# A gated cross-attention block and its feed-forward network: the first pair's products in fp32, and other orders of the engines' queues

### Which function is being tuned?

```python
# x, ctx: (16, 128, 256); 8 heads, so H = 16 groups of 8 rows
x = x + tanh(g_xattn) * mixer(layernorm(x), k, bias, ctx, ctx)
x = x + tanh(g_ffn)   * ffn(layernorm(x))

def mixer(v, k, bias, x1, x2):          # per group of 8 rows i, j
    kv = v[i] * x2[j]                   # over the length l
    y = causal_conv(kv, k) + kv * bias
    return sum over i of y[i, j] * x1[i]

def ffn(x):                             # 256 -> 704 -> 256
    h = silu(x @ gate_w.T * gate_s) * (x @ up_w.T * up_s)
    return h @ down_w.T * down_s
```

### What does the change do?

The first pair's gate and up products use the loaded weights `wgu` and a plain copy `xT_first` of the turned tiles, its second product the scaled `wd` and `h`, all in fp32; the other pairs go on with parts. The parts of gate and up weights that the second pair needs are made between the end of step 3 and step 6, and those of the down weights in steps 4 to 6 in two halves. Scaling the down weights comes earlier. From step 4 on, both second normalizations of a pair stand in the even step; tiles are turned ahead of the scores' second wave in odd steps, and after `mix` in even ones; `sum_skip` stands ahead of `mix` in even steps. The semaphore counts follow. The diff is cut to its core.

```diff
             def xT_high(h):
                 act.wait_ge(xT_done, h + 1)
+                if h < 2:
+                    nc.scalar.activation(xT_first[:, :, h * P:(h + 1) * P],
+                                         turn_ps[:, 0:L].rearrange("p (c n) -> p c n", c=KC), ACT.Copy
+                                         ).then_inc(xT_first_ready, 1)
+                    return
...
             def gate_up_chunk(dest, pair, at, w):
                 for c in range(KC):
+                    if pair == 0:
+                        last = nc.tensor.matmul(dest, wgu[:, c, at:at + w], xT_first[:, c, :], start=(c == 0),
+                                                stop=(c == KC - 1))
+                        continue
...
-                if pair == 0 and u < len(PORTIONS):
+                if pair == 2 and u < len(PORTIONS):
                     pe.wait_ge(wgu_lo_ready, u + 1)
...
                 if 0 in part:
                     pe.wait_ge(h_ready, units(pair, NU - 1 + s))
-                    pe.wait_ge(h_lo_ready, pair // 2 * SPLIT + SPLIT)
-                    if pair == 0:
-                        pe.wait_ge(wd_lo_ready, 1)
+                    if has_split_down(pair):
+                        pe.wait_ge(h_lo_ready, parts(pair, SPLIT))
+                        pe.wait_ge(wd_lo_ready, 2)
+                    else:
                         pe.wait_ge(wd_scaled, FULL)
...
                 for u in part:
-                    if u < SPLIT:
+                    if u < SPLIT and has_split_down(pair):
                         split_product(...)
                         continue
...
             # GpSimd, step 3
             mask_quarter(3, 0)
             inverse_std1(4)
+            scale_down(0)
             mask_quarter(3, 1)
             v_low(4)
             skip_terms(4)
+            scale_down(1)
             mask_quarter(3, 2)
             add_skip(3)
-            h_low(0, 0)
+            scale_down(2)
             c_low(5)
-            h_low(0, 1)
+            scale_down(3)
...
-            scale_down(0)
-            scale_down(1)
+            scale_down(4)
...
             # VectorE: taken out of steps 1 to 3
-            gate_up_low(0)
...
-            xT_low(0)
...
-            xT_low(1)
...
-            gate_up_low(1)
...
-            gate_up_low(2)
...
-            gate_up_low(3)
             statistics1(5)
             statistics2(2)
+            gate_up_low(0)
...
             # ScalarE, even steps (b is not None)
                     silu(b, 3)
-                take_quarter(k, 0)
-                if b is not None:
-                    h_high(b, 2)
+                    take_quarter(k, 0)
+                    if has_split_down(b):
+                        h_high(b, 2)
+                    center2(k - 2)
+                    normalize2(k - 2)
+                    if has_split_down(b):
+                        h_high(b, 3)
+                    take_quarter(k, 1)
+                    times_bias(upcoming(k - 1))
+                    spread_cT(k)
                     xT_high(k - 2)
...
                     v_high(upcoming(k))
+                    center2(k - 1)
+                    normalize2(k - 1)
+                    times_bias(upcoming(k))
...
             # ScalarE, the end of odd steps
                     v_high(upcoming(k))
-                center2(k - 1)
-                if a is not None:
-                    silu(a, 2)
-                normalize2(k - 1)
-                times_bias(upcoming(k))
...
             # TensorE
+                if b is not None:
+                    sum_skip(k)
                 mix(k - 1, 0)
-                if b is not None or k == 3:
+                if b is None and k >= 3:
                     turn_x(k - 2)
                 scores(k, 1)
                 mix(k - 1, 1)
-                sum_skip(k)
-                if b is not None:
+                if b is None:
+                    sum_skip(k)
+                else:
+                    turn_x(k - 2)
                     unit(b, 4)
-                elif k == 3:
+                if k == 3:
                     unit(a, 0)
-                elif k > 3:
-                    turn_x(k - 2)
                 scores(k, 2)
```

More of the change, by code:

```diff
@@ L60, in units, with has_split_down, parts @@
     return pair // 2 * NU + done
+def has_split_down(pair):
+    return pair is not None and pair > 0
+def parts(pair, done):
+    return (pair // 2 - 1) * SPLIT + done
 def landed(h):
@@ L130, in flamingo @@
         xT_lo = sb("xT_lo", [P, 2, KC, TOK], F32R)
+        xT_first = sb("xT_first", [P, KC, TOK])
         gate = sb("gate", [P, 2, TOK])
@@ L183, in flamingo @@
         mix_done, x1_ready = sem("mix_done"), sem("x1_ready")
-        xn_ready, xT_done, xT_hi_ready, xT_lo_ready = (
-            sem("xn_ready"), sem("xT_done"), sem("xT_hi_ready"), sem("xT_lo_ready"))
+        xn_ready, xT_done, xT_first_ready, xT_hi_ready, xT_lo_ready = (
+            sem("xn_ready"), sem("xT_done"), sem("xT_first_ready"), sem("xT_hi_ready"), sem("xT_lo_ready"))
         unit_done, silu_ready = sem("unit_done"), sem("silu_ready")
@@ L383, in h_low @@
             def h_low(pair, u):
-                pool.wait_ge(h_hi_ready, pair // 2 * SPLIT + u + 1)
+                pool.wait_ge(h_hi_ready, parts(pair, u + 1))
                 nc.gpsimd.tensor_tensor(h_lo[:, u, :], h_all[:, u, :], h_hi[:, u, :].bitcast(F32), ALU.subtract
@@ L420, in _ @@
             c_low(4)
+            inverse_std2(0)
             mask_quarter(2, 1)
-            inverse_std2(0)
             skip_terms(3)
+            add_skip(2)
+            mask_quarter(2, 2)
             inverse_std2(1)
-            mask_quarter(2, 2)
-            add_skip(2)
             mask_quarter(3, 0)
             inverse_std1(4)
+            scale_down(0)
             mask_quarter(3, 1)
@@ L447, in _ @@
                 if k == 4:
-                    scale_down(2)
-                    scale_down(3)
+                    scale_down(5)
+                if has_split_down(b):
+                    h_low(b, 2)
                 if b is not None:
-                    h_low(b, 2)
                     skip_terms(k + 1)
@@ L455, in _ @@
                 mask_quarter(k, 1)
+                if has_split_down(b):
+                    h_low(b, 3)
                 if b is not None:
-                    h_low(b, 3)
                     inverse_std1(upcoming(k))
-                    if k == 4:
-                        scale_down(4)
                     c_low(upcoming(k))
@@ L473, in _ @@
                 add_skip(k)
-                if k == 4:
-                    scale_down(5)
         @block.scalar
@@ L561, in xT_high @@
                 act.wait_ge(xT_done, h + 1)
-                if h >= 4:
+                if h < 2:
[3 more added lines that the diff above has]
+                    return
+                if h >= 6:
                     act.wait_ge(unit_done, units(h - h % 2 - 4, NU))
@@ L586, in zero_stack, with down_high @@
                                      ).then_inc(stk_zeroed[s], 1)
+            def down_high(n):
+                act.wait_ge(wd_scaled, 2 * (n + 1))
+                nc.scalar.activation(wd_hi[:, 2 * n:2 * n + 2, :], wd[:, 2 * n:2 * n + 2, :], ACT.Copy
+                                     ).then_inc(wd_hi_ready, 1)
             def h_high(pair, u):
@@ L640, in _ @@
             take_quarter(2, 2)
+            xT_high(0)
+            gate_up_high(3)
             center2(1)
             normalize2(1)
-            xT_high(0)
-            gate_up_high(3)
             take_quarter(3, 0)
             spread_cT(3)
+            act.wait_ge(wd_loaded, 3 * 16)
+            act.wait_ge(tanh_ready, 1)
+            nc.scalar.activation(wd_s[:, :], wd_s[:, :], ACT.Copy, scale=tanh_g[:, 1:2]).then_inc(wd_s_ready, 1)
             xT_high(1)
+            take_quarter(3, 1)
             center1(4)
-            take_quarter(3, 1)
             normalize1(4)
@@ L653, in _ @@
             times_bias(4)
-            act.wait_ge(wd_loaded, 3 * 16)
-            act.wait_ge(tanh_ready, 1)
-            nc.scalar.activation(wd_s[:, :], wd_s[:, :], ACT.Copy, scale=tanh_g[:, 1:2]).then_inc(wd_s_ready, 1)
             silu(0, 0)
             take_quarter(3, 2)
-            h_high(0, 0)
             c_high(5)
@@ L662, in _ @@
             silu(0, 1)
-            h_high(0, 1)
             silu(0, 2)
@@ L667, in _ @@
             v_high(5)
-            center2(2)
-            normalize2(2)
-            times_bias(5)
             for k in range(EARLY + 1, LAST + 1):
@@ L675, in _ @@
                     silu(b, 3)
-                take_quarter(k, 0)
-                if b is not None:
-                    h_high(b, 2)
-                    xT_high(k - 2)
[L680 to L687, removed]
-                if b is not None:
+                    take_quarter(k, 0)
+                    if has_split_down(b):
+                        h_high(b, 2)
+                    center2(k - 2)
+                    normalize2(k - 2)
+                    if has_split_down(b):
```

(93 more changed lines are left out.)

### What does the profiler show before the change?

One profiled execution on the slowest core, in us unless ns is written; L12 is line 12 of the kernel. 1 busy time (PEld: TensorE's weight loads), 2 busy tenths in 40 slices (PEclk: granted clock), 3 DMA queues, 4 the chain that ended last, 5 costly groups with the idle time before them and its releaser, 6 DMA issues.

```text
span 239.1 us, 6318 instructions
## 1 busy us (share of the span) xinstructions
PE 206.2 (86%) x2418; PEld 163.3 (68%) x2418; DVE 167.8 (70%) x305; ACT 127.5 (53%) x280; POOL 155.8 (65%) x192
## 2 busy tenths in 40 slices
PE   7557677986499999998999899999999999999894
PEld 7433443865386869686868687786868696878783
DVE  6877796996828688667868777868686877643331
ACT  3656655856634575548553766266745734443340
POOL 7777786689966579656965697757865755350130
PEclk9855997999979999999999999999999999999999
DMA  5789574334153042514153244402321201000101
GB/s 151 267 283 297 190 250 161 101 122 156 44 172 117 3 154 92 191 53 153 65 163 109 66 134 151 141 22 77 103 69 45 69 0 47 1 3 0 47 0 44
DMA packets 22213, 25.77 MB, mean 108 GB/s; under 512 B 2664, under 2 KB 18088, under 8 KB 22056
## 3 DMA queue, kind: packets, MB, share of 16 engines
q1 hardware_dynamic: 21616, 24.85, 31.7%
q10 hardware_dynamic: 568, 0.53, 0.7%
HBM read 10.69 MB, written 2.10 MB: 53 GB/s over the span
## 4 chain that ended last, share of the span: by engine, by line
PE 57%; POOL 14%; ACT 10%; DVE 9%; issue 8%; ACTq 0%; POOLq 0%; DVEq 0%
PE out_ps L963 15%; PE unit_ps L919 10%; PE unit_ps L921 8%; PE unit_ps L920 8%; PE unit_ps L1029 6%; PE g_ps L940 6%; POOL A L379 4%; POOL h_lo L385 3%; PE out_ps L986 3%; ACT gate L574 3%; DVE A L763 2%; ACT Gs L539 2%; POOL rstd L332 2%; POOL rstd L339 2%; ACT h_hi L590 2%
## 5 line engine op out<-in xcount | busy, mean ns | idle before, releaser
L763 DVE TENSOR_TENSOR A<-g_ps,ins 128x1536 f32<-128x1536 f32 x48 | 84.2, 1754 | 20.0 <-PE g_ps L940 19.8
L379 POOL TENSOR_TENSOR A<-Gs,ins 128x512 f32<-128x512 f32 x48 | 63.7, 1327 | 35.9 <-ACT Gs L539 35.9
L919 PE MATMUL unit_ps<-xT_hi,wgu_hi 128*128 128x256 f32 x176 | 52.9, 301 | 6.8 <-DVE xT_lo L797 3.0
L963 PE MATMUL out_ps<-A,cT_wide 128*32 128x128 f32 (+1 forms) x1024 | 51.2, 342 | 0.5 <-DVE skip L778 0.5
L920 PE MATMUL unit_ps<-xT_lo,wgu_hi 128*128 128x256 f32 x176 | 49.4, 281 | 0.0
L921 PE MATMUL unit_ps<-xT_hi,wgu_lo 128*128 128x256 f32 x176 | 49.4, 281 | 0.0
L804 DVE SCALAR_TENSOR_TENSOR h<-unit_ps,scal,gate 128x256 f32<-128x256 f32 (+1 forms) x48 | 23.2, 483 | 26.1 <-ACT gate L574 25.9
L940 PE MATMUL g_ps<-c_stk,v_stk 32*128 32x128 f32 (+1 forms) x512 | 28.4, 318 | 14.2 <-DVE A L763 8.9
L385 POOL TENSOR_TENSOR h_lo<-h,h_hi 128x256 fp32r<-128x256 f32 x32 | 23.5, 736 | 25.6 <-ACT h_hi L590 25.6
L919 PEld LDWEIGHTS unit_ps<-xT_hi,wgu_hi 128*128 128x128 f32 x176 | 33.1, 188 | 10.1 <-DVE xT_lo L797 4.0
L963 PEld LDWEIGHTS out_ps<-A,cT_wide 128*32 128x32 f32 x1024 | 28.9, 113 | 15.8 <-issue 5.5
(11 more groups left out here) (70 smaller groups left out, 299.4 us busy)
## 6 DMA issues: line engine op xcount, KB each, us to landing
ins<-packed SPq DMA_DIRECT2D x29, 256.0 KB, 3.2
c_stk<-c_sp SPq DMA_DIRECT2D x48, 128.0 KB, 2.1
v_stk<-v_sp SPq DMA_DIRECT2D x48, 128.0 KB, 2.1
out<-res SPq DMA_DIRECT2D x16, 128.0 KB, 2.1
wgu<-gate_up SPq DMA_DIRECT2D x1, 1408.0 KB, 7.2
wd<-down SPq DMA_DIRECT2D x1, 640.0 KB, 4.8
ins<-packed ACTq DMA_DIRECT2D x2, 256.0 KB, 4.7
ins<-packed SPq DMA_DIRECT2D x2, 128.0 KB, 2.6
```

The costliest lines, as they stand in the source:

```text
L379: nc.gpsimd.tensor_tensor(by_batch(A[:, a_slot(h, w), RG - 1, :], w), by_batch(Gs[:, w, :], w), T(h, w).unsqueeze(1).broadcast_to([P, n, B ...
L763: nc.vector.tensor_tensor(by_batch(A[:, a_slot(h, w), 0:RG - 1, :].rearrange("p r n -> p (r n)"), w), by_batch(g_ps[:, 0:RG - 1, :].rearra ...
L919: nc.tensor.matmul(dest, w_hi, a_hi, start=first, stop=False)
L963: last = nc.tensor.matmul(out_ps[rg * QUAD:(rg + 1) * QUAD, mb * P:L], w_at, A[:, a_slot(h, w), rg, n * width:(n + 1) * width], start=((mb ...
```

### What were the times without the change?

| what | value |
|---|---|
| time, median of 3 (lowest, highest) | 239.87 us (239.03, 244.23) |
| the profiled execution, its span | 240.9 us, 239.1 us |
| busy of the span | PE 206.2 us, DVE 167.8, POOL 155.8, ACT 127.5 |
| 62 to 68 us: PE busy, granted clock | 2.78 of 6 us, 0.77 |
| 68 to 74 us: PE busy, granted clock | 6.00 of 6 us, 0.95 |
| 99.5 to 125 us (one pair): PE busy, granted clock | 24.14 of 25.5 us, 1.00 |

### What was predicted before the run?

From about 26 to 74 us what feeds TensorE bounds the kernel, then TensorE itself. About 4.9 us from the opening and 5 from later pairs make 10, of which 8.5 is kept: 231.4 us, between 227 and 237.

### Faster or slower?

New time over old: 0.945, so faster.

The changed kernel takes 226.25 us (225.99 to 226.84, four runs), the kernel before 242.05 us beside it (239.03 to 244.53): a ratio of 0.945 with an interval from 0.941 to 0.949. The forecast of a faster kernel held, but the gain is larger than forecast: 226.25 lies just under the range's low end of 227. The profiled spans are 239.1 and 224.2 us, 14.9 us apart, and that difference can be followed through the trace.

The account below looks back on a forecast made before the run.

Parts of the forecast that it names:

- The opening: About 26 to 74 us: removed waits, clock and mask credits, less dearer fp32 arithmetic, were to net about 4.9 us.
- The removed waits: Before the first pair's products: TensorE's waits for scaled down weights and low parts of gate and up vanish, 4.6 us.
- the price of fp32: First pair: 22 + 8 products at 0.43 us, against 0.35 for three fp32r products, give TensorE 2.4 us more.
- The lower clock: Opening, behind the long wait: work done at the lower clock was to give back an estimated 0.8 us.
- The credit of 1.9 us for VectorE's masks: Opening: VectorE loses up to four subtractions from steps 1 to 3, so half of the 3.8 us mask wait goes.
- The steady stretch: Later pairs, TensorE busy 24.14 of 25.5 us: 0.8 us saved in each of some six pairs, about 5 us.
- the last two should close: Steady pairs: gaps for a copied quarter (0.5 us) and the turned tile's low part (0.3) close; h's 0.5 not counted.
- two steps later: With the first pair in fp32, the parts of the weights are wanted two steps later than before.
- other waits that would show: Whole kernel: waits behind those removed were to show, so 8.5 of the 10 us gain was kept.
- The strongest way to the other side: Even steps: skip_terms on GpSimd waits for ScalarE's late bias product, each slips about 1 us; with fp32's 2.4, 246 us.

### Why the forecast had the direction and missed the size

The main cause is that TensorE no longer waits for operations that stood behind others in the queues: its waits in the opening fell from 12.1 to 4.4 us, and in a later pair it works all of 25.5 us, where it was 24.14. The result has two parts, 8.0 us in the opening and 5.7 in the five pairs behind it. The orders from step 4 on make the second: alone they took the kernel from 240.17 to 233.33 us, five pairs from 127.36 to 120.02 us. In the opening none of the edits tried by itself closes the wait ahead of the first pair's second product: with the new orders alone TensorE waited 6.1 us there, for scaled weights; with the scaling early as well, 2.5 us, for the low part of h, at 229.53 us; with the first pair in fp32 and new orders in steps 2 and 3 as well, not at all, at 226.25 us. Neither fp32 nor the early scaling was tried with the old orders.

**The opening, forecast 4.9 us, measured 8.0.** The removed waits for scaled weights (3.4 us) and for the parts of gate and up (1.2) and the price of fp32 (2.4 us for 30 products) were read rightly: a product took 0.43 us in the run after, and those waits are gone from the opening. The Trainium skill, page FP8 and Floating Point Precision, section TensorE Precision Notes, gives true fp32 four passes through the array; 0.43 us against 0.12 us for one fp32r product, somewhat under four times, roughly agrees. Three terms were mis-sized.

The lower clock was put at 0.8 us, an estimate that named no row: before, the second product in parts ran from 65.22 to 70.74 us, 5.5 us, and at full clock its 24 fp32r and 4 instructions of fp32 would be 24 x 0.117 + 2 x 0.43 = 3.7 us, so the clock cost about 1.9. The rows of busy time in that stretch, before (start and end, length, PE, PEld, DVE, ACT, POOL busy with counts, granted clock, DMA share, GB/s):

```profile
64.00:66.00 2.00, 0.78 (x3) 0.81 (x4) 1.91 (x3) 1.38 (x3) 2.00 (x4) 0.81 0.00 0
66.00:68.00 2.00, 2.00 (x11) 2.00 (x11) 0.88 (x4) 0.51 (x1) 2.00 (x3) 0.50 0.36 123
68.00:70.00 2.00, 2.00 (x14) 1.88 (x14) 0.00 (x0) 0.91 (x2) 1.59 (x3) 0.84 0.43 143
```

The waits in steps 2 and 4 for the normalized tile (2.3 us), in step 4 for a copied quarter (0.9) and in step 3 for the skip product (0.5) were not counted at all, and they closed. The wait in step 2 and that for the skip product stayed at 1.1 and 0.5 us when only the orders from step 4 on were new, and are gone in every kernel with the changed orders of steps 2 and 3; which edit closed them was not tried.

The credit of 1.9 us for VectorE's masks came to nothing: TensorE waited 4.4 us for them from 26 to 70 us, against 3.8 us from 26 to 76 us before, although six subtractions, and not four, left steps 1 to 3 and only one came back there. The growth stands where the wait for the normalized tile was: before, TensorE waited 1.11 us for the tile and then 1.28 us for a mask, after, 1.93 us for the mask alone.

Together the waits of the opening fell by 7.7 us and the clock behind the long wait gave back 1.9, against 2.4 for fp32: 7.2 of the 8.0 us. The rest may be chance, as the clock first rose earlier: the granted clock from 20 to 26 us was 0.79 after and 0.64 before, which is worth about 0.9 us by an estimate from these shares.

**Why the wait closes.** The prediction gave it to the early scaling and to fp32 together without saying which. With the new orders, early scaling without fp32 moves the wait to the low part of h and leaves 2.5 of 6.1 us; the changed kernel with the scaling put back late leaves 1.1 us and takes 227.77 us, a ratio of 0.948 to the kernel before against 0.945, a difference within the intervals. Either does most of the work on that wait, since both bring forward what TensorE needs in GpSimd's queue: with the new orders alone, four low parts of h, 3.9 us, stand in it ahead of the last scaling that is waited for. That fp32 also helps by taking parts off ScalarE and VectorE is argued, not shown. With only the second product put back to parts TensorE waited 1.7 us there, and the kernel took 229.73 us, a ratio of 0.955; that fp32 for gate and up gained anything is not shown, as the kernel with both in parts, early scaling and the new orders from step 4 on has the same ratio.

**The steady stretch, forecast 0.8 us a pair and about 5 us, measured 1.5 us a pair and 5.7 us.** The step that failed is "the last two should close", of the three gaps that a pair left: the remaining one, 0.5 us for h, closed as well. That the sum is near the forecast is partly luck, as it is 1.5 us in four pairs and nothing in the first, not 0.8 us in each of six. I took it for a length of arithmetic, and it was an order: ScalarE's centering of a coming tile, which waits for statistics, stood ahead of the activation on which a unit depends. With that order put back in the changed kernel a pair takes 25.02 instead of 24.0 us and the kernel 231.77 instead of 226.25 (ratios of 0.966 and 0.945 to the kernel before). It is the only order that was put back by itself; which of the others closed the gaps for the turned tile and the copied quarter was not tried.

**What was given back.** The parts of the weights, wanted "two steps later", were not free there: from step 5 to step 7 the pair took 25.64 us, against 24.0 for a later one, with waits of 0.6 us for h, right behind a subtraction for the down weights on VectorE, and 0.5 for the low part of gate and up itself. With the orders alone, where these parts are made in the opening, five pairs took 120.02 us against 121.64 us: 1.6 us given back. The forecast kept 1.5 us for other waits that would show, which fits in size, but named none; the gain in front of it was too small.

**The strongest way to the other side**, a GpSimd queue held up by the bias product to 246 us, does not show. Its sum does not come out either: a microsecond in each of the six even steps from 4 to 14 that make such a term, and 2.4 us for fp32, would be 248 us. From 115 to 140 us the skip term waited 0.18 us for it once, and TensorE waited for none of GpSimd's work in that stretch.

In sum 8.0 us from the opening, 5.7 from five pairs, 0.9 from the rest and 0.2 from the start make up 14.8 of the 14.9 us between the spans of the two profiled executions.

### What carries over to other kernels?

In a queue of fixed order, look for an operation that waits for something not urgent and stands ahead of one on which the busiest engine depends: moving one activation ahead of such an operation was worth 1.0 us a pair here. Where TensorE waits for a product of several preparations, removing the last of them only shows the next (scaled weights, 6.1 us, then the low part of h, 2.5 us), so count the whole queue ahead of it. An arithmetic that is dearer by 0.08 us a product can be the cheaper one for a first round, when its preparations, and not TensorE, set the pace: here the second product in fp32 went with an opening 2.2 us shorter, while for gate and up no gain is shown.

### What did the runs show of the hardware?

The granted clock went to 0.50, which is 1.2 of 2.4 GHz, after TensorE's idle stretches of 3.4, 6.1 and 2.5 us ahead of the first pair's second product (in the second of them while TensorE still idled), and stayed 1.00 after those of 1.7 and 1.1 us, each in one profiled execution. The length of the idle stretch does not decide it alone: in step 3, right behind eight products of scores that followed an idle stretch of 1.93 us in both kernels, the same 24 instructions took 2.67 us in the changed kernel, mostly at the lower clock, and 1.50 us with the second product put back to parts.

```profile
36.04 2.67 PE L988 MATMUL out_ps<-A,cT_wide 128*32 128x256 f32 x24
```

```profile
37.16 1.50 PE L991 MATMUL out_ps<-A,cT_wide 128*32 128x256 f32 x24
```

The clock need not fall while the engine idles: with the new orders from step 4 on and early scaling, TensorE took up work at 61.55 us, its first triples of fp32r products came at full pace, and only then the clock fell, as these rows of busy time show.

```profile
60.00:62.00 2.00, 0.45 (x4) 0.48 (x5) 1.97 (x3) 0.00 (x0) 2.00 (x4) 1.00 0.19 66
62.00:64.00 2.00, 2.00 (x14) 1.81 (x13) 1.05 (x5) 1.44 (x3) 2.00 (x3) 0.78 0.04 16
64.00:66.00 2.00, 2.00 (x11) 2.00 (x10) 0.00 (x0) 0.80 (x2) 1.80 (x3) 0.50 0.61 206
```

GpSimd and VectorE hold each other up. In the kernel before, VectorE made the low parts of the down weights while GpSimd masked a quarter; here are the two operations, from the timeline (start us, us, operation):

```profile
60.71 1.35 DVE L897 TENSOR_TENSOR wd_lo<-wd,wd_hi 128x1024 fp32r<-128x1024 f32 x1 [1.25 <-ACT wd_hi L687]
...
60.94 2.25 POOL L379 TENSOR_TENSOR A<-Gs,ins 128x512 f32<-128x512 f32 x1
```

The mask takes 1.29 us in the median of 48; here 2.25, and it ends 1.13 us after VectorE's subtraction. With the second product put back to parts, the two start at the same recorded time, and here VectorE takes longer, and GpSimd's next operation too:

```profile
57.56 1.26 POOL L390 TENSOR_TENSOR A<-Gs,ins 128x512 f32<-128x512 f32 x1
58.79 1.70 POOL L396 TENSOR_TENSOR h_lo<-h,h_hi 128x256 fp32r<-128x256 f32 x1
```

```profile
57.56 2.34 DVE L917 TENSOR_TENSOR wd_lo<-wd,wd_hi 128x1024 fp32r<-128x1024 f32 x1
```

The same subtraction takes 2.34 instead of 1.35 us, and the low part of h 1.70 instead of its median of 0.74. The Trainium skill, page SBUF — State Buffer, section Who interferes with whom, says that a VectorE instruction with two inputs in SBUF contends with a GpSimd instruction that reads SBUF; these rows agree. So making the weights' parts in the opening also delayed GpSimd's queue, the one on which the second product waited: with the new orders from step 4 on and early scaling, a mask of 2.25 us (58.52 to 60.77 us) stood directly ahead of the last low part of h.
